# Gelu in place in its PSUM bank, more sine products on GpSimd, and the order that goes with it

**Profile.** How to read it: one execution, slowest core, us unless ns; L and a number is a source line. 1 busy time by engine, 2 the same in 40 slices (tenths; PEclk the granted TensorE clock), 3 DMA queues, 4 the chain that set the end, 5 groups by cost and what they waited for, 6 DMA issues and landing times.

```text
span 684.0 us, 13464 instructions
## 1 busy us (share of the span) xinstructions
PE 644.8 (94%) x3872; PEld 353.5 (52%) x3872; DVE 611.7 (89%) x1510; ACT 515.0 (75%) x1319; POOL 465.9 (68%) x372
## 2 busy tenths in 40 slices
PE   2778999999999999999999999999999999999996
PEld 2243655646464464656546465554645555454642
DVE  6979998788999989698999989789999989979997
ACT  3699975869778796679769696687967878678861
POOL 1999838586686857768585975759658695668600
PEclk9999999999999999999999999999999999999999
DMA  9748674755858346664767546465786555236634
GB/s 329 223 137 195 123 164 100 145 125 124 195 123 197 90 97 166 116 164 102 185 143 172 140 93 154 102 158 113 155 161 164 113 127 109 55 70 155 140 70 146
DMA packets 155159, 96.41 MB, mean 141 GB/s; under 512 B 122832, under 2 KB 123088, under 8 KB 155088
## 3 DMA queue, kind: packets, MB, share of 16 engines
q1 hardware_dynamic: 154944, 95.49, 59.9%
q10 hardware_dynamic: 144, 0.07, 0.1%
HBM read 43.10 MB, written 2.10 MB: 66 GB/s over the span
## 4 chain that ended last, share of the span: by engine, by line
PE 55%; DVE 24%; issue 7%; ACT 5%; POOL 4%; DMA 3%; SPq 1%; POOLq 0%; DVEq 0%; ACTq 0%
DVE part L1645 7%; PE ps_proj L2393 6%; PE ps_proj L2394 6%; PE ps_o L2486 5%; PE ps_o L2488 5%; PE ps_o L2487 5%; DVE prob L1694 4%; PE ps_o L2434 3%; PE ps_o L2436 3%; PE ps_o L2435 3%; DMA rope_sin<-part 2%; PE ps_proj L2374 2%; PE ps_proj L2376 2%; PE ps_proj L2375 2%; PE ps_s L2374 2%
## 5 line engine op out<-in xcount | busy, mean ns | idle before, releaser
L1645 DVE SCALAR_TENSOR_TENSOR part<-ps_proj,q_scale,part 128x512 f32<-128x512 f32 x192 | 143.0, 745 | 8.9 <-ACT part L909 3.6
L596 POOL TENSOR_TENSOR rot<-part,const 128x512 f32<-128x512 f32 x80 | 107.7, 1347 | 52.0 <-DVE part L1645 51.7
L612 POOL TENSOR_TENSOR rot<-rot,rope_sin 128x512 f32<-128x512 f32 x80 | 108.9, 1365 | 32.4 <-DVE rope_sin L1653 29.3
L2393 PE MATMUL ps_proj<-xnT_hi,wq_code 128*128 128x512 f16 x256 | 97.5, 381 | 9.8 <-DVE part L1645 5.2
L1694 DVE SCALAR_TENSOR_TENSOR prob<-ps_s,rowinv,prob 128x128 f16<-128x128 f32 (+1 forms) x256 | 92.0, 407 | 9.0 <-ACT prob L957 9.0
L2486 PE MATMUL ps_o<-wb_hi,aT_hi 128*128 128x512 f16 x256 | 97.2, 380 | 3.0 <-DVE aT_lo L1704 0.9
L2394 PE MATMUL ps_proj<-xnT_lo,wq_code 128*128 128x512 f16 x256 | 97.0, 379 | 0.0
L2488 PE MATMUL ps_o<-wb_hi,aT_lo 128*128 128x512 f16 x256 | 97.0, 379 | 0.0
L2487 PE MATMUL ps_o<-wb_lo,aT_hi 128*128 128x512 f16 x256 | 97.0, 379 | 0.0
L624 POOL TENSOR_TENSOR qT_lo<-rot,qT_hi 128x512 f16<-128x512 f32 x64 | 77.6, 1214 | 21.7 <-ACT qT_hi L923 21.6
L909 ACT ACTIVATE part<-ps_proj,q_scale 128x512 f32<-128x512 f32 x64 | 44.5, 695 | 40.6 <-PE ps_proj L2394 40.3
(11 more groups left out here) (110 smaller groups left out, 1744.4 us busy)
## 6 DMA issues: line engine op xcount, KB each, us to landing
code_ring<-codes SPq DMA_DIRECT2D x80, 256.0 KB, 3.4
rope_sin<-part SPq DMA_DIRECT2D x160, 128.0 KB, 2.4
w_stage<-w SPq DMA_DIRECT2D x32, 256.0 KB, 3.3
scale_buf<-scales SPq DMA_DIRECT2D x32, 256.0 KB, 4.2
yacc<-x SPq DMA_DIRECT2D x4, 512.0 KB, 5.1
pT<-prob SPq DMA_TRANSPOSE x64, 3.8
scale_buf<-x SPq DMA_DIRECT2D x1, 1024.0 KB, 6.6
b_stage<-x SPq DMA_DIRECT2D x1, 1024.0 KB, 5.3
```

The lines of the kernel that those rows point to most:

```text
L596: nc.gpsimd.tensor_tensor(rot[:, n % SLOTS, :], part[:, n % SLOTS, :], cos_t, ALU.mult).then_inc(cos_done, 1)
L612: nc.gpsimd.tensor_tensor(rot[:, n % SLOTS, :], rot[:, n % SLOTS, :], rope_sin[:, n % SLOTS, :], ALU.add).then_inc(rope_done, 1)
L1645: nc.vector.scalar_tensor_tensor(out=part[:, n % SLOTS, :], in0=ps_proj[k % 2][:, :], scalar=scale, in1=part[:, n % SLOTS, :], op0=ALU.mul ...
L2393: nc.tensor.matmul(ps_proj[k % 2][:, :], w, xnT_hi[:, k, tokens], start=True, stop=False)
```

**Timings so far.**

| | us |
|---|---|
| median of 3 runs | 686.38 (685.96 to 686.69) |
| the profiled execution, time | 685.82 |
| its span on the core | 684.0 |
| TensorE matmul busy | 644.8 (94%) |
| VectorE busy | 611.7 (89%) |
| ScalarE busy | 515.0 (75%) |
| GpSimd busy | 465.9 (68%) |

**Task.**

```
def _dequant(codes, scales):
    w = codes.astype(jnp.float32) - 8.0
    return w * jnp.repeat(scales, GS, axis=0)

# _rope: re = xe * cos - xo * sin ; ro = xo * cos + xe * sin
q = hidden_states @ _dequant(q_codes, q_scales)      # likewise k, v
q = _rope(q)
k = _rope(k)
scores = jnp.einsum('bhqd,bhkd->bhqk', q, k) * scale + mask[None, None]
attn = jax.nn.softmax(scores, axis=-1)
out = jnp.einsum('bhqk,bhkd->bhqd', attn, v)
return out @ _dequant(o_codes, o_scales)

h = jax.nn.gelu(jnp.einsum('bsd,df->bsf', input, inter_w) + inter_b, approximate=True)
out = jnp.einsum('bsf,fd->bsd', h, output_w) + output_b

xn = _layernorm(x, axis=-1)
s = attention(xn); g = _silu(ffn(xn))
x = x + s * g
```

**Change tried.** Gelu writes its result back to the projection bank that it reads, and ScalarE and VectorE take the high and the low half from there; `h_full` goes. The next fill of that bank now waits for the low half (`h_lo_done`) and no longer for gelu. Gelu's wait for an earlier low half, which kept `h_full` from being overwritten, goes too. Of the ten sine products of a pass seven are now on GpSimd, five before: K0, Q0, Q2, Q3, Q4, Q5 and Q7, where it was K0, Q1, Q3, Q4 and Q6. The lists of all five engines and of the DMA queue are put in a new order; of this one repeated pass of TensorE's list is shown in part.

```diff
-SINES_ON_POOL = ["K0", "Q1", "Q3", "Q4", "Q6"]
+SINES_ON_POOL = ["K0", "Q0", "Q2", "Q3", "Q4", "Q5", "Q7"]
...
-        h_full = sb("h_full", [P, 2, 512], F32)
...
             else:
-                pe.wait_ge(gelu_done, 4 * g + 2 * int(name[1]) + part + 1)
+                pe.wait_ge(h_lo_done, 4 * g + 2 * int(name[1]) + part + 1)
...
                 act.wait_ge(ffn1_done, n + 1)
-                after(act, h_lo_done, n - 1)
                 for j in range(2):
                     c, m = slice(256 * j, 256 * j + 256), 4 * (g // 2) + 2 * p + j
-                    last = nc.scalar.activation(h_full[:, p, c], ps_proj[p][:, c], ACT.Gelu_apprx_tanh,
+                    last = nc.scalar.activation(ps_proj[p][:, c], ps_proj[p][:, c], ACT.Gelu_apprx_tanh,
                                                 bias=b1_col[:, m:m + 1], scale=FFN1_EVAC)
                 last.then_inc(gelu_done, 1)
...
-                nc.scalar.activation(hT_hi[:, i, 2 * p:2 * p + 2, :], h_full[:, p, :], ACT.Copy, scale=H_SCALE
+                nc.scalar.activation(hT_hi[:, i, 2 * p:2 * p + 2, :], ps_proj[p][:, :], ACT.Copy, scale=H_SCALE
                                      ).then_inc(h_hi_done, 1)
...
-                nc.vector.scalar_tensor_tensor(out=hT_lo[:, i, o, :], in0=h_full[:, p, :], scalar=H_SCALE,
+                nc.vector.scalar_tensor_tensor(out=hT_lo[:, i, o, :], in0=ps_proj[p][:, :], scalar=H_SCALE,
                                                in1=hT_hi[:, i, o, :], op0=ALU.mult, op1=ALU.subtract
                                                ).then_inc(h_lo_done, 1)
...
                 ffn1(turn - 1, 1, 0, 0)
                 ffn1(turn - 1, 1, 0, 1)
                 ffn1(turn - 1, 1, 1, 0)
                 ffn1(turn - 1, 1, 1, 1)
-                ffn2(turn - 1, 0, 1, 1)
+                ffn2(turn - 1, 0, 0, 1)
+                scores(turn - 1, 2, 1)
                 scores(turn - 1, 2, 2)
                 project(turn, "K0", 0)
-                attend(turn - 1, 1, 1)
+                ffn2(turn - 1, 0, 1, 0)
                 project(turn, "K0", 1)
```

More of the change, by code:

```diff
@@ L412, in _ @@
-            swap(1, "K0")
             load_codes(2, 0)
+            swap(1, "Q0")
             transpose_prob(0, 2, 1)
             load_codes(2, 1)
+            swap(1, "Q1")
+            transpose_prob(0, 3, 0)
+            swap(1, "Q2")
+            swap(1, "Q3")
             load_codes(2, 2)
[L417 to L421, removed]
+            load_w1(1, 0)
+            transpose_v(1, 0)
@@ L464, in _ @@
-            swap(5, "Q3")
-            transpose_v(5, 0)
+                swap(turn, "Q1")
+                load_w1(turn - 1, 3)
+                transpose_prob(turn - 1, 3, 0)
+                swap(turn, "Q2")
+                load_w2(turn, 0)
+                load_w2(turn, 1)
+                swap(turn, "Q3")
+                transpose_prob(turn - 1, 3, 1)
+                load_codes(turn + 1, 2)
+                load_w1(turn, 0)
+                transpose_v(turn, 0)
+            load_codes(6, 3)
@@ L478, in _ @@
             swap(5, "Q6")
-            load_w1(5, 0)
             swap(5, "Q7")
             transpose_prob(5, 1, 1)
+            transpose_v(5, 1)
+            load_codes(6, 9)
+            swap(6, "K0")
+            transpose_prob(5, 2, 0)
+            transpose_prob(5, 2, 1)
+            load_w1(5, 2)
+            swap(6, "Q0")
             load_codes(7, 0)
[L483 to L486, removed]
+            swap(6, "Q1")
@@ L487, in _ @@
+            load_w1(5, 3)
+            transpose_prob(5, 3, 0)
             load_codes(7, 1)
-            load_w1(5, 2)
-            transpose_prob(5, 2, 1)
+            swap(6, "Q2")
             load_codes(7, 2)
-            load_w1(5, 3)
-            swap(6, "Q0")
+            load_w2(6, 0)
+            load_w2(6, 1)
+            swap(6, "Q3")
+            transpose_prob(5, 3, 1)
             load_codes(7, 3)
-            swap(6, "Q1")
-            transpose_prob(5, 3, 0)
-            load_w2(6, 0)
+            transpose_v(6, 0)
@@ L735, in _ @@
[L735 to L738, removed]
+                rope_cos(turn - 1, "Q6")
+                rope_cos(turn - 1, "Q7")
+                rope_sum(turn - 1, "Q6")
+                rot_lo(turn - 1, "Q5")
+                rot_lo(turn - 1, "Q6")
+                rope_sin_product(turn - 1, "Q7")
+                v_split_lo(turn - 1, 1)
                 rope_sum(turn - 1, "Q7")
@@ L754, in _ @@
+            rope_sin_product(6, "Q0")
+            rope_sum(6, "Q0")
+            rot_lo(6, "K0")
+            scale_b(6, 3)
             rot_lo(6, "Q0")
+            rope_cos(6, "Q1")
             v_split_lo(6, 0)
-            rot_lo(6, "Q1")
             rope_cos(6, "Q2")
+            rope_sum(6, "Q1")
+            rope_sin_product(6, "Q2")
             rope_sum(6, "Q2")
             rope_cos(6, "Q3")
-            rot_lo(6, "Q2")
+            rot_lo(6, "Q1")
             rope_sin_product(6, "Q3")
@@ L1027, in _ @@
             first_partial(0, "Q0")
+            read_b(0, 0)
+            read_v(0)
+            split_hi_w1(-1, 1)
+            first_partial(0, "Q1")
             xT_hi(0, 4)
-            read_b(0, 0)
-            split_hi_w1(-1, 1)
-            read_v(0)
-            xT_hi(0, 5)
-            first_partial(0, "Q1")
+            split_hi_b(0, 0)
+            read_b(0, 1)
             split_hi_w1(-1, 2)
             v_first_partial(0, 0)
+            read_b(0, 2)
+            first_partial(0, "Q2")
@@ L1051, in _ @@
+            gelu(0, 0, 0)
+            h_split_hi(0, 0, 0)
+            gelu(0, 0, 1)
+            h_split_hi(0, 0, 1)
+            rot_hi(0, "Q2")
+            first_partial(0, "K1")
             exps(0, 0, 0)
             exps(0, 0, 1)
-            gelu(0, 0, 0)
-            gelu(0, 0, 1)
-            first_partial(0, "K1")
-            rot_hi(0, "Q2")
+            first_partial(0, "Q4")
+            rot_hi(0, "Q3")
             prob_hi(0, 0, 0)
-            rot_hi(0, "Q3")
+            exps(0, 0, 2)
@@ L1059, in _ @@
+            split_hi_b(0, 1)
             prob_hi(0, 0, 1)
-            first_partial(0, "Q4")
-            exps(0, 0, 2)
             first_partial(0, "Q5")
-            h_split_hi(0, 0, 0)
+            v_first_partial(0, 1)
+            split_hi_w2(0, 1)
+            rot_hi(0, "K1")
+            split_hi_b(0, 2)
             exps(0, 0, 3)
-            split_hi_w2(0, 1)
-            split_hi_b(0, 1)
+            split_hi_w2(0, 2)
+            first_partial(0, "Q6")
             prob_hi(0, 0, 2)
+            v_split_hi(0, 1)
@@ L1099, in _ @@
-            prob_hi(0, 1, 3)
-            exps(0, 2, 1)
-            gelu(0, 1, 1)
-            rot_hi(0, "Q7")
-            first_partial(1, "K0")
-            prob_hi(0, 2, 0)
+            prob_hi(0, 1, 0)
+            prob_hi(0, 1, 1)
+            read_k(1)
+            exps(0, 1, 2)
+            exps(0, 1, 3)
+            aT_split_hi(0, 0, 1)
+            gelu(0, 1, 0)
+            h_split_hi(0, 1, 0)
+            rot_hi(0, "Q5")
+            read_q(1, 0)
+            prob_hi(0, 1, 2)
+            prob_hi(0, 1, 3)
@@ new lines, in _ @@
+            gelu(0, 1, 1)
+            split_hi_w2(0, 3)
+            rot_hi(0, "Q6")
+            read_q(1, 1)
+            h_split_hi(0, 1, 1)
+            exps(0, 2, 0)
+            first_partial(1, "K0")
+            rot_hi(0, "Q7")
+            aT_split_hi(0, 1, 0)
+            exps(0, 2, 1)
+            read_b(1, 0)
+            prob_hi(0, 2, 0)
+            prob_hi(0, 2, 1)
+            first_partial(1, "Q0")
+            read_q(1, 2)
+            read_q(1, 3)
+            read_v(1)
+            read_b(1, 1)
@@ L1185, in _ @@
+            rot_hi(1, "Q6")
+            h_split_hi(1, 1, 0)
+            split_hi_w1(1, 0)
+            gelu(1, 1, 1)
+            h_split_hi(1, 1, 1)
+            first_partial(2, "K0")
             exps(1, 2, 1)
-            read_q(2, 1)
+            rot_hi(1, "Q7")
             prob_hi(1, 2, 0)
+            exps(1, 2, 2)
             prob_hi(1, 2, 1)
-            rot_hi(1, "Q6")
-            gelu(1, 1, 0)
-            h_split_hi(1, 1, 0)
-            gelu(1, 1, 1)
-            split_hi_w1(1, 0)
@@ L1216, in _ @@
-            rot_hi(2, "K0")
-            exps(1, 3, 3)
-            h_split_hi(1, 1, 1)
-            for turn in range(3, 6):
-                first_partial(turn - 1, "Q2")
+            rot_hi(2, "K0")
+            read_b(2, 3)
+            split_hi_w1(1, 2)
+            exps(1, 3, 3)
+            rot_hi(2, "Q0")
+            prob_hi(1, 3, 1)
+            split_hi_w1(1, 3)
+            first_partial(2, "Q2")
+            for turn in range(3, 7):
+                prob_hi(turn - 2, 3, 2)
+                prob_hi(turn - 2, 3, 3)
@@ L1245, in _ @@
-                split_hi_w2(turn - 1, 3)
+                split_hi_w2(turn - 1, 0)
+                h_split_hi(turn - 1, 0, 0)
+                split_hi_w2(turn - 1, 1)
+                gelu(turn - 1, 0, 1)
+                rot_hi(turn - 1, "Q3")
```

(266 more changed lines are left out.)

1577 lines of the change are left out of this document (640 added, 937 removed).

**Outcome.** The edit cost 0.54% of the run time.

The kernel with the change takes 690.55 us (median of 17 runs, 688.94 to 693.56), the kernel before 686.53 us in 17 runs beside it. The ratio is 1.0054 with a 95% interval of 1.0040 to 1.0068: slower by half a per cent.

What follows compares the result with a forecast made beforehand. TensorE was taken as the bound, busy 492.61 of 500 us mid-kernel. VectorE's relief -7, busier GpSimd +1.5 and held bank +1.5 gave -4 us, so 686.4 becomes 682.4 us, range 674 to 692.

Steps and rivals of the forecast that it cites:

- the held bank: Projection bank held until both halves are taken, some 1.3 us longer, 32 times; charged 1.5 us in all.
- a start and an end: Start and end of the kernel, reordered too; the prediction said it couldn't size them.
- Relief of VectorE: VectorE loses about 28 of 612 busy us, which removes about 7 us of waits over all passes.
- Half of the 10.9 us: From 100 to 600 us, weight loads' waits for VectorE's accumulation (6.5) and V sum (4.4); 5.5 us removed.
- The busier GpSimd: GpSimd gains 16 products, 21 us; gives back a quarter of its 5.8 us wait (low half of Q), about 1.5 us.
- The strongest way to the other side: TensorE waits for the held bank at 32 gelus, 0.3 us each, about 10 us; 692 us; slower given 0.29.
- a relief that was hidden anyway: Other half of the strongest way to the other side: VectorE's relief was hidden anyway, against about 10 us of bank waits.
- the gaps: Recorded idle time between TensorE's matmuls from 100 to 600 us, 7.4 us, taken as small; only idle time can be won.

**Why the prediction was wrong.**

**The cause of the outcome.** In lists that weren't made for them both operations cost time, and the new lists only just fail to win it back. In the lists of the kernel before (the old lists), with nothing moved but the splits and the products, gelu in its projection bank together with two more sine products on GpSimd took 712.75 us, 3.7% more than the kernel before (ratio 1.0369, 1.0344 to 1.0394). The change, with both operations in the lists made for them (the new lists), is 0.54% slower. Taken in this order the operations cost 3.7 points and the new lists gave some 3.1 back; what remains is the loss. The parts don't simply add up, though. With gelu to SBUF again in the new lists the kernel took 701.02 us (ratio 1.0209), with two products back on VectorE, at the better of two places tried, 696.27 us (1.0127): no run of the new lists without one of the operations was as fast as the change. The prediction took the operations for a gain by themselves, and left the order to a discount on the held bank and a start and an end that it couldn't size.

**Relief of VectorE, predicted to bring 7 us: the step that failed.** The work itself was sized well. 28 us were to leave VectorE; 23.8 left (611.7 to 587.9 us busy): 13.0 at the low half of the hidden layer, where 13.2 were forecast, and 10.5 at the sine products, where 14.8 were, since each of those left took 1098 ns and not 922. But the freed time became idle time: span less busy time is 72.3 us before and 101.4 after. Its longest waits in the kernel after:

```profile
DVE hT_lo L1655 <- ACT hT_hi L992: 31.0, 17, 3.2
DVE part L1559 <- PE ps_proj L2301: 11.9, 21, 1.0
```

The first line was 3.4 us in the kernel before. The bank has to be given back soon, so the low half stands early in VectorE's list, and an engine that works through its list in order then waits for the whole chain ahead of it on ScalarE. One such chain in the kernel after, as ScalarE ran it (start us, duration us), and VectorE's line behind it:

```profile
321.49 1.28 ACT L982 ACT_TABLE_LOAD   x1
322.78 0.81 ACT L982 ACTIVATE ps_proj<-ps_proj,b_col 128x256 f32<-128x256 f32 x2
323.51 0.63 ACT L928 ACTIVATE qT_hi<-rot 128x512 f16<-128x512 f32 x1
324.03 0.60 ACT L992 ACTIVATE hT_hi<-ps_proj 128x512 f16<-128x512 f32 x1
...
324.66 0.69 DVE L1655 SCALAR_TENSOR_TENSOR hT_lo<-ps_proj,hT_hi 128x512 f16<-128x512 f32 x1 [3.09 <-ACT hT_hi L992]
```

A table load of 1.28 us, gelu, another tile's high half and the high half of the hidden layer: VectorE stood idle for 3.09 us. The Trainium skill, "ScalarE activation tables: per-element evaluation and per-set limits", section "What a function is on this engine", puts functions of different sets one load of 1283 ns apart; the trace agrees, with 16 loads of 1283 ns at gelu. The place in the list makes VectorE idle, and not the bank: with gelu to SBUF again in the new lists it still idled 30.1 us there. From 100 to 600 us the weight loads' wait for VectorE's accumulation was 6.5 us before and 6.9 after, and for its V sum 4.4 and 4.1, so 10.9 us before and 11.0 after; for its sums of the Q fills it rose from 4.0 to 10.7. Half of the 10.9 us was to go, and none did. In the old lists relief alone brought nothing either: two products moved to GpSimd took 15.8 us off VectorE (611.7 to 595.9 us busy), and the kernel was 0.39% slower. That needn't hold in every order: in the new lists gelu to SBUF made VectorE busier by 15.4 us and the kernel some 10 us slower.

**The held bank, predicted to cost 1.5 us.** Lost time here is what TensorE lost ahead of a piece of work: what lies between two starts of matmuls above the fixed pitch of the first. The fills of K, which come right after gelu in the ring of banks, lost 2.7 us before and 4.8 after, so 2.1 us: the size is about right. From gelu's end to the low half's end the bank was held for 1.8 us in the median, where 1.3 were forecast. The reason given, that the new order puts other matmuls there, is what the runs show, at a price that the prediction didn't see. With gelu in its bank in the old lists alone the kernel took 707.50 us (ratio 1.0295) and the fills of K lost 28.2 us, 25.5 more than before. The strongest way to the other side, 32 waits of TensorE of 0.3 us each and 692 us in all, had a mechanism that is there without the new order, and larger: 25.5 us over 32 banks, 0.8 us each. In the change itself the fills of K lost 2.1 us more and not 10, so that its 692 us lie near the measured 690.55 us by luck; its other half, a relief that was hidden anyway, is what happened. With the new order VectorE waits ahead of the low half in TensorE's place.

**The busier GpSimd, predicted to cost 1.5 us.** This term was too small. By the waits that it was taken from it fits: from 100 to 600 us the weight loads waited 7.4 us for GpSimd's low half of Q, 1.6 more than the 5.8 before. But over the whole kernel the lost time ahead of the scores, which wait for the low half of Q, grew by 4.9 us, from 2.6 to 7.5. Two more sine products in the old lists, and nothing else, took it to 6.4 us and the kernel to a ratio of 1.0039 (1.0024 to 1.0055), though the balance of that profile doesn't put its whole loss there. GpSimd has room on average, 69% busy, but its product stands in the chain of one tile: sum, swap, sine, sum, high half, low half, and then the scores. A product takes 1281 ns there and 922 on VectorE before, and GpSimd's list stops when a swap isn't there: it idled 39.9 us ahead of its products, against 24.2 before. That wait came with the new lists, since it was 20.8 us with seven products in the old ones.

**The start, the end and the gaps, put at nothing or too small.** Of the 5.3 us that the change lost more, 2.2 were lost ahead of 100 us and 0.6 behind 600 us, where the prediction had no term. And from 100 to 600 us the gaps between the recorded matmuls, 7.4 us, understate what TensorE loses: the starts show 17.2 us before and 19.7 after.

**What is shown and what isn't.** Shown: the bank and the products each cost time in the old lists, the bank by TensorE's own wait for the low half, and the change in lost time matches that of the spans within 0.4 us, 1.2 us in one run. That the bank costs as much in any order of the old lists isn't shown, as the splits had one place only. Not settled: whether the 4.9 us ahead of the scores in the new lists are due to the products or to the order. Two products moved back to VectorE in the new lists left them at 9.8 us in a kernel at 1.0127, but VectorE's list wasn't made for them. The trace shows one more hand in it. In the pass with TensorE's longest idle time ahead of the scores, 1.1 us, the sum of Q6 was ready at 404.60 us, and ScalarE took its high half at 405.62 only, behind a table load and a gelu; exchanging the two might delay the bank in turn, and it wasn't tried.

**What to carry to other kernels.**

Where engines work through fixed lists, time taken off an engine counts only if its next piece of work can start: look up what the engine will wait for in the place where the work gets shorter, before the busy time saved is called a gain. Writing a result back to the buffer that it came from made its reader faster here (687 against 1093 ns for the low half), but it makes every reader part of the time that the buffer is held; cost it by the next writer's wait, here 25.5 us, and then ask what order would cover it. A single operation undone in lists that were arranged around it tells little, since one product seven entries too early in VectorE's list cost 24 us here, some 10 of them at half of TensorE's granted clock; do the operations alone in the old lists too. And look at the granted clock of both profiles before a difference of a few us is put down to a wait.

**What the hardware showed that wasn't expected.**

VectorE's low half of the hidden layer depends on where its float32 source lies. These are its durations in the kernel before, from SBUF, and after, from PSUM (ns, min/median/max):

```profile
L1741 DVE SCALAR_TENSOR_TENSOR hT_lo<-h_full,hT_hi x32: 675/1101/1397, 63.4 to 665.2; 128x512 f16<-128x512 f32 x32
```

```profile
L1655 DVE SCALAR_TENSOR_TENSOR hT_lo<-ps_proj,hT_hi x32: 674/690/692, 44.3 to 663.9; 128x512 f16<-128x512 f32 x32
```

The shortest is the same from both; from PSUM all 32 take it, from SBUF the median is 1.6 times as long. The Trainium skill, "Trainium Architecture — The Big Picture", section "What this means for kernel authors", says that on the engines' side of SBUF VectorE and GpSimd alone contend, for a port pair that one of them locks. The trace agrees. In the kernel before, 4 of the 32 low halves ran while GpSimd ran nothing, and took 677 to 685 ns; 13 ran with GpSimd busy throughout, and took 1093 to 1385 ns. From PSUM the 25 with GpSimd busy throughout took 674 to 692 ns. The place in the list isn't it: with gelu to SBUF in the new lists the low half took 1249 ns on average, with gelu in its bank in the old lists 684. The sine products on VectorE, whose operands all lie in SBUF, show the same: in the kernel before the 14 of 40 without GpSimd took 673 to 693 ns, after the change only 3 of 24 ran so, and the mean went from 922 to 1098 ns.
